# The first features' tiles stand two adjacency pieces earlier in every engine's order

**Profiler page.** The page is one execution under the profiler, slowest core; times in us unless marked ns, Lnnn a source line. Parts: engine busy times, 40 slices in busy tenths (PEclk is TensorE's granted clock), DMA queues, the critical chain, the costliest instruction groups (busy, mean ns, idle before and its releaser), DMA issues.

```text
span 2071.2 us, 25725 instructions
## 1 busy us (share of the span) xinstructions
PE 2025.4 (98%) x10360; PEld 1467.8 (71%) x10360; DVE 1319.7 (64%) x2043; ACT 998.2 (48%) x1303; POOL 105.3 (5%) x174
## 2 busy tenths in 40 slices
PE   5999999999999999999999999999999999999999
PEld 4888875555545555554555588888888888888887
DVE  7855540000044242425438999999999999999675
ACT  6755340000020000001003778787888888787964
POOL 0011340000000000000000000000000000000000
PEclk9999999999999999999999999999999999999999
DMA  9998352010321213301048757364645546362400
GB/s 380 396 348 286 113 187 68 21 41 21 102 51 46 77 46 107 129 31 62 31 69 346 165 190 220 128 206 145 182 159 174 187 128 222 113 238 81 113 12 20
DMA packets 103895, 292.20 MB, mean 141 GB/s; under 512 B 45728, under 2 KB 52640, under 8 KB 87264
## 3 DMA queue, kind: packets, MB, share of 16 engines
q1 hardware_dynamic: 88400, 216.32, 31.8%
q0 software_dynamic: 10528, 66.36, 10.0%
q10 hardware_dynamic: 4848, 7.87, 1.0%
HBM read 249.04 MB, written 33.09 MB: 136 GB/s over the span
## 4 chain that ended last, share of the span: by engine, by line
PE 87%; DVE 6%; DMA 3%; ACT 2%; issue 1%; SPq 0%; POOL 0%; DVEq 0%; ACTq 0%
PE ps L1849 39%; PE ps L1764 32%; PE ps L1624 9%; PE ps L1779 7%; DMA big<-in_adj_t 2%; DMA work<-in_adj_t 2%; DVE feat L1451 1%; DVE feat L1455 1%; ACT big L721 1%; DVE work L1541 0%; DVE big L1541 0%; PE ps L1702 0%; PE ps L1835 0%; DVE work L1556 0%; SPq L370 0%
## 5 line engine op out<-in xcount | busy, mean ns | idle before, releaser
L1764 PE MATMUL ps<-big,feat 128*128 128x512 fp8e4 x3072 | 669.5, 380 | 4.2 <-DVE feat L1271 4.2
L1764 PEld LDWEIGHTS ps<-big,feat 128*128 128x128 f16 x3072 | 301.1, 98 | 366.4 <-DVE feat L1271 5.2
L1849 PE MATMUL ps<-big 128*128 128x257 f32 x2048 | 449.5, 380 | 2.4 <-ACT big L989 2.4
L1849 PE MATMUL ps<-big,work 128*128 128x257 f32 x2048 | 449.3, 380 | 0.8 <-ACT work L989 0.8
L1849 PEld LDWEIGHTS ps<-big 128*128 128x128 f32 x2048 | 388.2, 190 | 58.8 <-ACT big L989 3.6
L1849 PEld LDWEIGHTS ps<-big,work 128*128 128x128 f32 x2048 | 388.3, 190 | 57.1 <-ACT work L989 1.5
L1624 PE MATMUL ps<-feat,big 128*128 128x256 f16 x2048 | 224.8, 273 | 0.0
L1624 PEld LDWEIGHTS ps<-feat,big 128*128 128x128 fp8e4 x2048 | 199.9, 98 | 23.5
L721 ACT ACTIVATE big<-big 128x2048 bf16<-128x2048 f32 (+1 forms) x124 | 182.6, 1487 | 17.2 <-DMA big<-in_adj_t 17.1
L981 ACT ACTIVATE big<-feat,uv_sb 128x512 f32<-128x512 f32 x256 | 163.2, 708 | 21.3 <-PE ps L1849 21.2
L981 ACT ACTIVATE work<-feat,uv_sb 128x512 f32<-128x512 f32 x256 | 163.3, 712 | 15.5 <-PE ps L1849 13.2
(11 more groups left out here) (166 smaller groups left out, 1245.8 us busy)
## 6 DMA issues: line engine op xcount, KB each, us to landing
big<-in_adj_t SPq DMA_DIRECT2D x64, 1024.0 KB, 7.0
feat<-in_adj POOLq DMA_DIRECT2D x56, 1024.0 KB, 5.2
big<-in_adj_t SPq DMA_DIRECT2D x80, 512.0 KB, 10.5
feat<-h_spill SPq DMA_DIRECT2D x31, 512.0 KB, 4.1
work<-in_adj_t SPq DMA_DIRECT2D x27, 512.0 KB, 8.5
x_spill<-work SPq DMA_DIRECT2D x24, 512.0 KB, 2.7
h_spill<-work SPq DMA_DIRECT2D x24, 512.0 KB, 3.6
feat<-in_adj_t SPq DMA_DIRECT2D x21, 512.0 KB, 9.9
```

What stands on the lines that cost most here:

```text
L1764: ins = mm(ps[:, bank + f, :], parts[:, j, h, f * P:(f + 1) * P], adj_units[:, c, j, :], start=(fresh and h == 0), stop=(end and h == 1), ...
L1849: return mm(ps[:, 4 * s + t, 0:YW], quads[k % RING][:, jj, t * P:(t + 1) * P], Yb[:, j, s, :], start=(j == 0), stop=(j == NT - 1), skip_gr ...
```

**Timings so far.**

| what | value |
|---|---|
| median of three runs | 2073.0 us |
| profiled execution, its time and its span | 2073.08 us, 2071.2 us |
| TensorE busy in the span | 2025.4 us (98%) |
| VectorE, ScalarE busy in the span | 1319.7 us (64%), 998.2 us (48%) |
| 30 to 40 us: TensorE, VectorE, ScalarE busy | 7.37, 9.42, 8.27 us |
| 40 to 50 us: the same, granted TensorE clock 0.83 | 7.46, 8.90, 9.14 us |
| 50 to 60 us: the same | 7.46, 9.51, 10.00 us |
| 70 to 130 us: TensorE busy | 60.00 us |
| 160 to 200 us: TensorE busy | 40.00 us |
| DMA engines' busy share in each stretch of 10 us from 10 to 130 us | 1.00 to 1.04 |
| DMA engines' busy share, 130 to 160 and 160 to 200 us | 0.87, 0.85 |
| longest TensorE wait after 70 us and before 210 us | 1.86 us, until the last count at 207.33 us |

**Task.**

```python
h = jnp.maximum(_layernorm(x), 0.0)
A = adj + jnp.eye(N)
deg = A.sum(axis=1)
dinv = jnp.where(deg > 0, rsqrt(deg), 0.0)
A = A * dinv[:, None] * dinv[None, :]
R = h[:2048] @ weightr
D = h[2048:] @ weightd
x = x + leaky_relu(A @ concatenate([R, D]) + bias)
...            # three further layers, all on the same adjacency
```

**Change tried.**

`FIRST_TILE` goes from 2 to 0, so ScalarE makes tile `n` beside piece `n`, copies transposed pair `q` at `n = 2q + 2` and no longer at `2q + 4`, and VectorE copies finished pair `q` at `n = 2q + 5` and no longer at `2q + 7`. The small product `rows_of_a` follows pair 5 and no longer pair 6 on TensorE, and its copy stands at `n` = 15 and no longer 17. The statistics, the means, the casts, the counts, the degree sums and the scaling by degrees keep their pieces; the work itself is the same.

```diff
-    FIRST_TILE = 2
+    FIRST_TILE = 0
...
-                if n == 17:
+                if n == 15:
                     act.wait_ge(wa_ps_ready, 1)
                     copy(wa_sb[:, :, :], ps[:, 3, 0:2 * FB].rearrange("p (k s) -> p k s", s=2)).then_inc(wa_ready, 1)
...
-                if q == 6:
+                if q == 5:
                     rows_of_a()
```

**Estimate beforehand.** TensorE's nearly unbroken work from 59.63 us to about 205 us was taken as the bound, its start deciding the time. 2073.0 + 4.4 (late square root) - 0.9 (small gaps closed) = 2076.5 us, range 2071.5 to 2079.5 us.

**Outcome.** The kernel needs nearly the same time, 0.49% more.

The changed kernel took 2082.81 us, the median of four runs (2080.09 to 2086.89), against 2072.84 us of the kernel before (2072.05 to 2074.09): a ratio of 1.0049, with a 95% interval of 1.0032 to 1.0067. That is slower by 10.0 us, where 3.5 us were forecast, and above the range that ended at 2079.5 us.

The account below looks back on a forecast made before the run.

Parts of the forecast that it names:

- What counts is when TensorE's unbroken work starts, and a shift reaches the end nearly whole: TensorE, 59.63 to about 205 us: works almost without a break, so a shift of its start reaches the end nearly whole.
- ScalarE asks for pair 7 at piece 16, about 4 us earlier than before, and waits for it behind the count, which comes 0.6 us later; the first square root moves by 4.4 us: ScalarE at the first degree sums: waits until about 43.8 us; square root from 45.11 to about 49.5 us, 4.4 us in the sum.
- way to the slower side: Late square root carried whole, and pair 6's product on TensorE at the low clock behind a longer wait: 2079 us.
- The lead is lost at the means: Means of tiles 24 to 27: the two-piece lead is lost; tile 24 comes near 61 us, the 59.63 us product 3.5 us later.
- No term for the second degree sums: TensorE's second degree sums: the forecast's sum gave them no delay; only the first sums' count was timed, about 0.6 us later.
- 0.9 us are closed on the way: Between the late square root and the end: small gaps close on the way, taking 0.9 us off the forecast time.

**Why the prediction was wrong.**

The forecast was 2076.5 us, with 2079.5 us as its upper end, and 2082.81 us were measured. The main cause of the 10.0 us over the kernel before is that TensorE kept its degree sums ahead of the tile pairs 7 and 15 while those pairs' tiles and copies moved two adjacency pieces ahead. The count that the sums need, made by VectorE, comes at its old piece, so the pairs, ready early, stood behind it, and ScalarE and VectorE stood behind the pairs. With the sums moved one pair later and nothing else, the kernel took 2073.05 us beside 2070.84 us of the kernel before, a ratio of 1.0007 where the change has 1.0049. The second cause is the means of the tiles, which kept their pieces: with the statistics moved two pieces ahead alone it was 2075.58 us (1.0023), and with both 2068.52 us (0.9991). With the sums and the means left as in the change and only the two engines' copies of the pairs put back at their old pieces, it was 2070.42 us (0.9998).

- *What counts is when TensorE's unbroken work starts, and a shift reaches the end nearly whole.* In the main right. From the products at 73.67 us before and 81.31 us after, TensorE had no wait up to the last sums in the trace after. Of the 7.64 us there 5.94 us were left at the last degree sums, because the kernel before waited 1.86 us there and the changed one did not; about another 1.2 us were lost later (the spans differ by 7.1 us), in the attention, where TensorE waited 3.24 and not 1.68 us and the 32 matmuls behind that took 8.89 and not 7.20 us. The start was put at the product of 59.63 us, though, forecast 3.5 us later and measured 5.49 us later, and the work behind it was not unbroken in the new order.
- *ScalarE asks for pair 7 at piece 16, about 4 us earlier than before, and waits for it behind the count, which comes 0.6 us later; the first square root moves by 4.4 us.* Right in mechanism, too small in size. ScalarE asked only at 41.87 us, as it had first stood 1.13 us for tile 16's means (the 43.20 us of before, from which the forecast counted, is the start of the copy, 0.34 us after it was asked for), and the count came 1.12 us later. ScalarE waited 2.91 us and again 0.99 us, and the square root moved by 5.85 us, from 45.11 to 50.96 us. What was missing is the product of pair 6 at the low clock, 3.62 us, which now held pair 8 and VectorE. The kernel before had a product of 3.57 us at the same place, and nobody waited for it. With TensorE kept busy ahead of it by 32 transposes, it took 1.89 us, and the kernel 2079.68 us beside 2081.66 us, with overlapping runs: a small part of the loss at most. The forecast had the low clock only as its way to the slower side, at 2079 us.
- *The lead is lost at the means.* The cause was named and given no price of its own. Only tile 24 was looked at, and there ScalarE waited just 0.28 us. The lead was gone long before: in the first 100 us ScalarE waited seven times and 10.9 us in all for means, where the kernel before has 1.2 us. At tile 20 it was 2.35 us, and TensorE then waited 3.64 us for tile 21, where it had waited 0.64 us. With the statistics two pieces ahead TensorE's wait was 1.18 us. Earlier statistics took 4.5 us off where the sums had been moved too (2073.05 to 2068.52 us), and brought the ratio from 1.0049 to 1.0023 where they had not.
- *No term for the second degree sums.* This is the step that failed outright: that the count comes at its old piece was looked at for the first sums alone. Ahead of pair 15 TensorE now waited 2.43 us for the second count. VectorE makes it behind its copy of the product of pair 13, and that product is TensorE's last work ahead of the sums, so the wait is one trip from TensorE over VectorE and back. It was 2.43 us in all four traces that had the sums ahead of pair 15 and the copies two pieces early, and 0.27 us in both that took the sums one pair later. Against the trace of before the delay went from 5.42 us at the first adjacency product to 8.02 us there.
- *0.9 us are closed on the way.* The other way round: TensorE was busy 2.95 us less from 40 to 60 us, and idle 2.45 us more up to the last degree sums.

On VectorE's and ScalarE's order the Trainium skill, page "TensorE: Matmul & The Clock Gate", section "Architectural detail", says that these two engines are strict first in, first out. The traces agree: in the changed kernel VectorE did nothing in the 3.73 us ahead of one copy, though the statistics of tile 21 stood behind it, whose input was there (those of tile 20, from the same chunk of x, had been taken at 41.58 us).

What is open: how the 7 to 8 us that came back with the sums divide between the first and the second place, as both were moved together; and why the medians, 9.65 and 10.0 us over, lie above the first trace's 7.1 us. That trace is of the fastest of its four runs. In a second trace of the changed kernel TensorE was as long idle up to the last sums (33.02 and 32.81 us) but busy for 183.47 and not 180.46 us, and the last sums came at 216.49 and not 213.27 us: more matmuls at the low clock made this difference. How often they do is not shown. Slower matmuls alone do not make the loss, either: with the copies put back TensorE was busy for 179.72 us up to the last sums, nearly as long as in the changed kernel, but idle for only 25.94 us, and nothing was lost.

**What to carry to other kernels.**

When work is moved ahead in orders that are fixed on every engine, list each step that the moved work passes in any engine's queue and that waits for something that did not move: here the degree sums and the tiles that wait for their means. Such a step turns from a consumer into a gate, and a blocking copy on a second and third engine carries its wait to all else that these engines do. Move the gates by the same distance (2068.52 us here, beside 2070.84 us of the kernel before), or leave the copies where they are (2070.42 us), and look at every place where the gate recurs, not at the first alone.

**What the runs showed of the hardware.**

TensorE's clock fell in places where the engine had been idle for a short time only, and not each time. The product behind the first sums took 3.57 us in the kernel before, after a wait of 1.84 us, and 3.62 us in the changed kernel, after 4.08 us, both at a granted clock of 0.50; after 0.59 us, with 32 transposes put ahead of it, it took 1.89 us, and so it did after a wait of 2.00 us in the kernel with the copies put back. Behind one and the same wait of 3.64 us the four transposes took 0.66 us in one trace of the changed kernel and 1.12 us in the other; these are the two levels of 2.4 and 1.2 GHz. The same page of the Trainium skill, "TensorE: Matmul & The Clock Gate", in "What's actually happening", says that the throttled state is the default and activity releases it; the run with the transposes agrees.

The clock granted over a whole execution differs between the two kernels: 0.992 to 0.994 in all eight runs of the changed kernel, and 0.995 to 0.999 in 37 of the 38 runs of the kernel before that the experiments were compared with. The one run of the latter at 0.993 took 2078.16 us, where the other 30 on its chip took 2069.26 to 2074.58 us. The changed kernel spread over 6.8 us in its first four runs (2080.09 to 2086.89); that the clock makes this spread is likely by the two traces and not shown.
